# Draining an eight-batch transformer block: which engine shifts batch 6 and dequantises batch 5, and where ScalarE squares the last batch

### Which function is being tuned?

```python
h = _layernorm(x, axis=-1) * (1 + ca) + sa
x = x + ga * _L0_attn_ref(h, Wq, bq, Wk, bk, Wv, bv, Wo, bo)
h = _layernorm(x, axis=-1) * (1 + cb) + sb
x = x + gb * _L0_ffn_ref(h, weight, bias)
# _L0_ffn_ref
xq, xs = _mx_quantize(x2)      # scale: max |block| / 7.5; value: nearest point of the FP6 (e2m3) grid
wq, ws = _mx_quantize(w2)
xd = (xq * xs[..., None]).reshape(x2.shape)
wd = (wq * ws[..., None]).reshape(w2.shape)
out = xd @ wd.T + bias
```

### What was edited?

Batch 6's shift goes from VectorE to GpSimd, which now does the whole of `modulate` for that batch; batch 5's dequantising goes from VectorE to GpSimd behind it (`dequantise_early`), and batch 5's scales are for that kept in SBUF and not in PSUM. GpSimd's gating of batch 7's FFN weights (`gate_ffn(LAST)`) comes behind these and behind the power for half 0 of batch 7. On TensorE batch 6's transposes stand between the two FFN halves of batch 5, and no longer behind both. On ScalarE the rounding of batch 6 comes ahead of the squares of batch 7's half 1, and the normalising of that half comes behind the rounding of half 0 and behind the copy of batch 6's transposed values.

```diff
-        fifth_scale, fifth_inv = (ps23[:, 0, NT * NB * i:NT * NB * i + NT * NB] for i in range(2))
+        fifth_inv = ps23[:, 0, 0:NT * NB]
...
             if b == TAIL + 1:
-                return tail_amax, fifth_scale, fifth_inv
+                return tail_amax, kept_scale, fifth_inv
...
             engine.wait_ge(scaled, n_scaled)
+            if b == LAST - 1:
+                engine.wait_ge(s_prod, NO * B)
             if 0 < b < LAST - 1:
                 engine.wait_ge(s_z, b)
...
             gate_ffn(LAST - 1)
-            scale_sixth()
+            modulate(pool, nc.gpsimd, LAST - 1)
+            dequantise_early(LAST - 2)
+            rstd_after(LAST, 0)
             gate_ffn(LAST)
-            rstd_after(LAST, 0)
             rstd_after(LAST, 1)
...
             ffn(LAST - 2, 0)
+            xd_transposes(LAST - 1)
             ffn(LAST - 2, 1)
-            xd_transposes(LAST - 1)
             ffn(LAST - 1, 0)
...
             evacuate_xd(LAST - 2)
+            quantised(LAST - 1)
             squares_after(LAST, 1)
-            quantised(LAST - 1)
-            norm_last(1)
             quantised(LAST, 0)
             evacuate_xd(LAST - 1)
+            norm_last(1)
             quantised(LAST, 1)
...
             quantise(LAST - 2)
-            shift_sixth()
             last_variance()
-            dequantise(LAST - 2)
             block_maxima(LAST - 1)
             quantise(LAST - 1)
             modulate(dve, nc.vector, LAST, 0)
```

More of the change, by code:

```diff
@@ L692, in far_product @@
                                         ALU.mult).then_inc(s_far, 1)
[L694 to L699, removed]
             def dequantise_early(b):
@@ L1793, in invert_scales @@
                 nc.vector.reciprocal(beside_scores, kept_scale[:, :]).then_inc(s_post, 1)
[L1795 to L1800, removed]
             def dequantise(b, half_=None):
```

### What did one profiled run look like?

The page is one execution under the profiler, slowest core; times in us unless marked ns, Lnnn a source line. Parts: engine busy times, 40 slices in busy tenths (PEclk is TensorE's granted clock), DMA queues, the critical chain, the costliest instruction groups (busy, mean ns, idle before and its releaser), DMA issues.

```text
span 278.3 us, 4396 instructions
## 1 busy us (share of the span) xinstructions
PE 253.6 (91%) x1356; PEld 162.7 (58%) x1356; DVE 249.4 (90%) x318; ACT 210.8 (76%) x564; POOL 209.4 (75%) x159
## 2 busy tenths in 40 slices
PE   6999996999999998799999999999999578997885
PEld 1754565258636843485568654766468445895664
DVE  3699899989998999999889998999984999999970
ACT  2377896785888896989889997998776736666753
POOL 6201339996998999999999899999999899945100
PEclk9999997999999999999999999999999999999999
DMA  7752996696695489327944796069803875730006
GB/s 226 191 194 78 297 312 179 205 351 196 212 320 182 141 273 319 127 98 252 341 143 132 221 361 197 19 204 364 247 1 116 255 212 180 227 133 15 0 5 224
DMA packets 54386, 53.90 MB, mean 194 GB/s; under 512 B 4094, under 2 KB 52812, under 8 KB 54364
## 3 DMA queue, kind: packets, MB, share of 16 engines
q1 hardware_dynamic: 54364, 53.63, 60.4%
HBM read 44.89 MB, written 8.72 MB: 193 GB/s over the span
## 4 chain that ended last, share of the span: by engine, by line
DVE 32%; PE 30%; ACT 14%; POOL 13%; issue 8%; DMA 1%; DVEq 0%; POOLq 0%; ACTq 0%
POOL pv_buf L681 7%; DVE prod L1758 6%; DVE pv_buf L1894 5%; PE ps L847 5%; PE ps L1111 5%; DVE prod L1894 4%; PE ps L1032 4%; DVE prod L1747 4%; PE ps L980 3%; ACT x_norm L1217 3%; ACT dump L1240 2%; PE ps L876 2%; POOL h L394 2%; POOL x_norm L389 2%; PE ps L834 2%
## 5 line engine op out<-in xcount | busy, mean ns | idle before, releaser
L681 POOL TENSOR_TENSOR pv_buf<-pv_buf 128x1024 f32<-128x1024 f32 x48 | 113.8, 2370 | 5.0 <-DVE pv_buf L1894 0.8
L1758 DVE TENSOR_TENSOR prod<-ps,kT 128x1024 f32<-128x1024 f32 (+4 forms) x70 | 75.0, 1107 | 0.0
L1894 DVE TENSOR_TENSOR pv_buf<-v_shift,ps 128x1024 f32<-128x1024 f32 x49 | 59.0, 1209 | 1.0 <-POOL pv_buf L681 1.0
L876 PE MATMUL ps<-wT,h_cen 128*128 128x256 f32 x128 | 29.9, 379 | 0.0
L847 PE MATMUL ps<-hT,wT 128*128 128x512 f32 x64 | 29.6, 603 | 0.0
L858 PE MATMUL ps<-hT,wT 128*128 128x512 f32 x64 | 29.4, 599 | 0.0
L876 PEld LDWEIGHTS ps<-wT,h_cen 128*128 128x128 f32 x128 | 23.9, 190 | 6.4 <-issue 3.8
L980 PE MATMUL ps<-prod,sel_sum 128*32 128x512 f32 x208 | 25.0, 598 | 2.0 <-DVE prod L1758 1.5
L1032 PE MATMUL ps<-wo_g,w_raw 128*128 128x256 f32 x112 | 26.4, 379 | 0.0
L662 POOL TENSOR_TENSOR rstd<-var,minus_half 128x4 f32<-128x4 f32 x8 | 8.1, 1017 | 20.5 <-ACT var L1244 19.0
L1032 PEld LDWEIGHTS ps<-wo_g,w_raw 128*128 128x128 f32 x112 | 21.2, 190 | 3.5
(11 more groups left out here) (220 smaller groups left out, 570.7 us busy)
## 6 DMA issues: line engine op xcount, KB each, us to landing
v_shift<-v_rows SPq DMA_DIRECT2D x56, 512.0 KB, 5.5
x_in<-in_L_attn_x SPq DMA_DIRECT2D x8, 512.0 KB, 4.0
v_rows<-v_base SPq DMA_DIRECT2D x8, 512.0 KB, 3.0
x_res<-in_L_attn_x SPq DMA_DIRECT2D x8, 512.0 KB, 6.1
out_x<-outb SPq DMA_DIRECT2D x5, 512.0 KB, 4.7
rows_mod<-mod_rows SPq DMA_DIRECT2D x7, 256.0 KB, 6.1
x<-in_L_wmod SPq DMA_DIRECT2D x1, 1024.0 KB, 8.1
row_ga<-mod_rows SPq DMA_DIRECT2D x8, 128.0 KB, 3.0
```

The costliest lines, as they stand in the source:

```text
L681: nc.gpsimd.tensor_tensor(dst, dst, ring(b, n)[:, t:NT, :], ALU.add).then_inc(s_add, 1)
L876: mm = nc.tensor.matmul(ps23[:, k2, col:col + D], h_cen[:, k, P * t:P * t + P], wT[:, 2, k, :], start=(t % 2 == 0 and k == 0), stop=(t % 2 ...
L1758: nc.vector.tensor_tensor(prod[:, n, :, o:L], ps01[:, :, o:L], kT[:, b % 2, :, 0:L - o], ALU.mult).then_inc(s_prod, 1)
L1894: nc.vector.tensor_tensor(dst[:, at, :].rearrange("p t (h e) -> p t h e", e=DH), v_n.rearrange("p t (h e) -> p t h e", e=DH), weights, ALU ...
```

### What were the times without the change?

| | |
|---|---|
| median of 3 runs | 280.76 us (280.75 to 281.2) |
| the profiled execution | 280.1 us, span 278.3 us |
| busy over the span | PE 91%, DVE 90%, ACT 76%, POOL 75% |
| granted clock of TensorE | 0.994 over the span, 1.00 from 245 us on |
| busy in 250 to 257 us | PE 5.41, DVE 6.79, ACT 4.35, POOL 4.21 us |
| busy in 262 to 268 us | PE 4.43, DVE 5.79, ACT 2.71, POOL 0.34 us |
| busy in 268 to 273 us | PE 5.00, DVE 2.12, ACT 2.89, POOL 0.00 us |
| last attention product of VectorE | starts at 248.80, two of them, 1.54 us together |
| first half of batch 7's projection | matmuls from 252.46 us, 1.97 us |

### What happened to the run time?

The changed kernel took 283.96 us (median of 4 runs, 283.65 to 285.24) against 280.75 us before, so 3.2 us slower by the medians. The profiled execution took 284.03 us, its span 282.1 us.

A forecast was written before the change was run, and what follows sets the result against it. The end was taken to hang on VectorE's batch 7 work and TensorE's dense FFN work from batch 6. TensorE's gain is lost to the late normalising: 280.76 + 0.8 = about 281.5 us, range 280.8 to 282.2.

The forecast's parts named there:

- batch 5's dequantising off VectorE: Draining: VectorE rid of 1.21 us; its work up to batch 7's first quantised half comes about 1.1 us earlier.
- GpSimd's own time: Batch 5's dequantising on GpSimd behind the shift: takes 1.91 us, starts earlier, ends near 256.6 us.
- The shift saves nothing: Batch 6's shift off VectorE: no gain, VectorE would wait until about 254.4 us for batch 7's first projection half.
- The late normalising: ScalarE normalises batch 7's second half last: ready near 266.15 us, 1.75 us later; last two FFN halves end 0.8 us later.
- The way to the other side: Batch 7's second-half chain stays within TensorE's slack, batch 6's earlier FFN decides: about 280.1 us; chance of faster 0.12.

### Why the prediction had the direction and not the size

The prediction was 281.5 us (280.8 to 282.2), slower by some 0.8 us; measured were 283.96 us, slower by 3.2 us (ratio 1.0126, interval 1.0094 to 1.0158). Two causes make the loss, each about half of it. First, VectorE's small instructions wait until a long GpSimd instruction ends: with those waits removed and all else as changed, the kernel took 282.19 us, and the loss fell from 1.26% to 0.66%. Second, the new order lets ScalarE normalise batch 7's second half too late: that order alone, without the work moved to GpSimd, took 282.07 us and cost 0.61%. With both taken out the ratio was 0.9998.

**The step that failed: batch 5's dequantising off VectorE.** It was to bring VectorE's later work forward by 1.1 us, so batch 6's division, at 259.04 us before, to about 257.9 us. Measured is 260.19 us, in a trace that enters the draining 0.37 us early, so 2.6 us later than forecast and 1.5 us later than before. The sum had taken GpSimd's work as free for VectorE. Two stretched instructions are on that path: 1.88 - 0.15 = 1.73 us and 1.15 - 0.18 = 0.97 us, together 2.7 us. A third, 0.6 us at 251.14 us, cost VectorE nothing at once, since it waited for the projection behind it. But it put back batch 5's division and rounding, and so the start and end of GpSimd's dequantising by some 0.5 us, and it is that end for which the subtraction waited. Each of the three ended within 0.05 us of a GpSimd instruction's end. That it is the operands that decide, and not the load on the engines, the kernel with the waits removed shows: with one input in PSUM the same subtraction took 0.15 to 0.16 us under the same dequantising. The Trainium skill states this in "SBUF — State Buffer", section "Who interferes with whom": VectorE and GpSimd share one pair of SBUF ports, which an instruction holds whole until it ends; VectorE needs it for two inputs in SBUF, and for scalings that run from SBUF to SBUF in a two-port mode, while a reduction never does. The traces agree with the operands that it names: block maxima from SBUF (1.21 us) ran beside GpSimd's 2.36 us instruction at full speed, the scaling into PSUM took 0.20 us beside such an instruction before, and the same scaling into SBUF took 0.81 us after. So keeping batch 5's scales in SBUF for GpSimd made a wait too. That an instruction holds the pair until it ends is borne out by GpSimd's long instructions, but not by a short one. In the run with the work on GpSimd and the orders of before, VectorE's addition with two inputs in SBUF started 0.05 us behind GpSimd's power of 0.70 us, and took the 0.69 us that it takes alone:

```profile
262.02 0.70 POOL L672 TENSOR_TENSOR rstd<-var,minus_half 128x2 f32<-128x2 f32 x1 [2.27 <-ACT var L1281]
...
262.08 0.69 DVE L396 TENSOR_TENSOR v_shift<-v_shift 128x512 f32<-128x512 f32 x1
```

**GpSimd's own time: right in length, late in place.** Dequantising there was put at 1.91 us, ending near 256.6. It took 1.93 us and ended at 256.83 us, with the 0.37 us at 257.20, so 0.6 us late: it had waited 0.52 us for ScalarE's rounding of batch 5, which the third stretched instruction had put back.

**The shift saves nothing: right.** VectorE then idled for 0.50 us until the first half of batch 7's projection was there.

**The late normalising: right in mechanism, and nearly in size.** The forecast let ScalarE's rounding, copy and normalising follow each other and came to 1.75 us of delay after a gain of 1.1 us, so 2.85 us by the order itself, of which TensorE had 0.9 us of slack, so 1.95 us at the end. With the order alone VectorE's scaling of that half started at 267.04 us, in a trace 0.25 us early, where it had been 264.40: 2.89 us. The last copy from PSUM started 1.87 us later (277.05 for 275.18), 2.1 us with the 0.25 us, and the median time rose by 1.6 us. Which of the order's moves costs how much is not separated. In the changed kernel, putting the normalising alone ahead of the rounding won only 0.3 us: the squares of that half still stood behind batch 6's rounding, and the chain then ran through them, GpSimd's power, the normalising, the rounding and the copy.

**TensorE's clock: not thought of.** The forecast took every matmul at the durations of before. In the profiled execution TensorE ran at 1.2 GHz from about 260 to 266 us, and batch 6's transposes, which lie on the chain that ended last, took 1.73 us for 1.09. ScalarE's copy behind them began 1.13 us after the start of the rounding ahead of it, where with the waits removed it began 0.62 us after it. These 0.5 us and the 2.6 us above make 3.1 of the 3.2 us by which VectorE's scaling of the second half came behind its forecast (268.96 + 0.37 = 269.33 for 266.15).

What the clock costs in the median is not settled, but it does not account for the cost of the waits. In the new order the times hardly follow it. With that order alone two runs with a mean clock of 0.998 took 282.10 and 282.14 us and two with 0.988 took 282.02 and 282.04 us. In the changed kernel with twelve filler matmuls in place of three, which did not keep the clock up, a run with 0.994 took 284.27 us, two with 0.987 and 0.988 took 283.71 and 283.49 us, and one with 0.982 took 285.05 us. In the order of before they do follow it. There the kernel with the work on GpSimd took 281.63 us at 0.993 and 282.11 and 282.22 us at 0.988, and with the waits removed as well 279.21 to 279.82 us at 0.994 and 280.67 to 281.16 us at 0.988. The kernel before differed by 0.37 us between these two sets of runs (280.49 and 280.12 us). With that taken off, the waits cost 0.8 us at the lower and 1.5 us at the higher mean clock, an estimate from few runs, and the clock about 1.2 us once the waits are out. The clock fell in a kernel without the three waits too, so they are not its only cause.

**The way to the other side** (the second half stays within TensorE's slack, 280.1 us) did not come about: with the normalising moved ahead of the rounding the kernel still took 283.38 us, 1.12% over the time before. Nearest to it comes the kernel with the waits removed and the orders of before. There batch 6's division started 0.9 us earlier than before (257.98 + 0.15 us for 259.04), and the time was 279.82 us beside 280.12, with a ratio of 0.9998: a gain is not told from the noise.

### What carries over to other kernels?

Work moved from VectorE to GpSimd is not free for VectorE: list what VectorE does during the moved instruction, and look at each instruction's operands. Where one has two inputs in SBUF, or scales from SBUF to SBUF, count a wait up to the end of GpSimd's instruction, even for 128x2 values. Count too what hangs on each stretched instruction on other engines, the moved one among them. Then put one input (or the output of a scaling) into PSUM, or place the long instruction elsewhere. When an engine's order is changed, follow the last group in the new order to its consumer: a slack of 0.9 us pays for less than one 1.02 us normalising.

### What did the runs show of the hardware?

The wait also goes the other way, and the profile books it as busy as well. GpSimd's power on 128x2 values takes 0.70 us beside VectorE work with at most one input in SBUF; behind a VectorE dequantising with both inputs in SBUF (263.88 to 265.04 us) it took 1.48 us. After:

```profile
263.88 1.16 DVE L1798 TENSOR_TENSOR zq<-q,tail_scale 128x1024 f32<-128x1024 fp8e4 x1
264.11 1.48 POOL L672 TENSOR_TENSOR rstd<-var,minus_half 128x2 f32<-128x2 f32 x1 [4.38 <-ACT var L1281]
```

The trace of before had shown this already. There the power took 0.70 us beside the dequantising of batch 5, whose scales lay in PSUM, and 1.15 us behind an addition with both inputs in SBUF:

```profile
256.06 1.21 DVE L1809 TENSOR_TENSOR zq<-q,ps 128x1024 f32<-128x1024 fp8e4 x1
256.22 0.70 POOL L670 TENSOR_TENSOR rstd<-var,minus_half 128x2 f32<-128x2 f32 x1 [2.71 <-DVE var L1642]
...
260.90 0.69 DVE L394 TENSOR_TENSOR v_shift<-v_shift 128x512 f32<-128x512 f32 x1
261.00 1.15 POOL L670 TENSOR_TENSOR rstd<-var,minus_half 128x2 f32<-128x2 f32 x1 [3.81 <-ACT var L1285]
```

So a stretched small instruction in the trace of before is a sign to look for ahead of such a move. A single instruction can slip ahead: VectorE's addition at 254.89 us, 0.01 us ahead of GpSimd's start, took 0.16 us, and the subtraction behind it 1.88.
